# An attention of 16 units with the routed combination inside it: unrolled, heads scaled at the output sum, weight parts made under the experts

## The chip, the cores and the metric

One core of a Trainium2 chip runs the whole program. The metric is the device time of one execution in microseconds (us), lower is better. Engines: PE (TensorE), DVE (VectorE), ACT (ScalarE), POOL (GpSimd), SP (SyncE, which here only issues DMAs).

## The reference, cut to what matters

A vision-language decoder block of four parts, each added to a residual x of 1024 tokens (4 sequences of 256) by 256 features:

```python
x = x + tanh(g_xattn[0]) * fp8_product(layernorm(x), ctx)
x = x + tanh(g_ffn[0]) * moe32(layernorm(x))          # 32 experts, 4 per token, and a shared one
x = x + tanh(g_xattn[1]) * attention(layernorm(x), ctx)
x = x + tanh(g_ffn[1]) * moe8(layernorm(x))           # 8 experts, 2 per token, and a shared one
```

and of these the two that the change touches:

```python
# moe32: expert e works on a buffer of 256 slots
act = silu(buf[e] @ w1[e]) * (buf[e] @ w3[e]);  eo[e] = act @ w2[e]
routed[token] += eo[expert, slot] * share             # 4 times for each token
out = residual + routed + shared

# attention: 4 sequences, 16 query heads on 4 key heads of 128; 256 context keys and 256 own keys
q = rope(rms_norm(z @ Wq.T));  k = rope(rms_norm([ctx, z] @ Wk.T));  v = [ctx, z] @ Wv.T
attn = softmax(q @ k.T / sqrt(128)) @ v;  out = attn @ Wo.T
```

## The kernel before, in words

The program is a row of stages; each is one block with an instruction stream for every engine, and the streams wait for one another by semaphores. A stage ends when all its streams have ended. A product that must be exact to fp32 is made of fp32r parts: a high part (a rounded copy, made by ACT) and a low part (the difference, made by DVE or POOL), and three products: high by high, high by low, low by high.

**`stage_b_route`** (line 268) computes the routing and the shared expert, projects the context's keys and values, and loads the attention's weights wkv, wq and wo (5.2 MB) with three DMAs of SP.

**`stage_b_experts`** (line 521) runs the 32 experts. Expert e on PE is, in this order: `turn(e + 1)` (4 transposes of the next expert's slots x, L618), `up_proj(e)` (8 matmuls, L627), `down_proj(e - 1)` (L634). ACT copies the transposed slots to exT (L654) and makes the gate (L657); DVE multiplies (`hid`, L678) and copies the output. SP's step e loads the slots of expert e (L564, 256 KB, a ring of `RB = 4` buffers), and from the fifth step stores the output of expert e - 4 (L576) and loads the weights of expert e + 4 (`load_expert`, L517 and L518, a ring of `NB = 8`). The first and last 8 steps are unrolled, those between are a loop. POOL meanwhile finishes the context's keys in ctx_kv.

**`stage_b_combine`** (line 687) gathers the routed outputs of all 1024 tokens: for each of 8 tiles of 128 tokens 4 indirect DMAs on POOL (L717), each followed by a multiply-and-add into Z on DVE (L732), then a residual addition and the statistics, and for each half of the tiles a Newton iteration and the layer norm (L742). PE transposes the result (L750) to zT. SP stores ctx_kv to DRAM (kvbuf, 8 DMAs). ACT, DVE and POOL split the whole of wkv and wq in high and low parts (L756, L728, L721).

**`stage_c`** (line 784) is the attention in 16 units, one for each sequence and key head (4 query heads, 8 tiles of 128 queries by 512 keys). `over_units` runs unit 0, a loop of two units a round, and three units at the end. In unit u each of the 8 tiles t goes: `score` (PE, 3 matmuls), the maximum (DVE, L1115), the exponential with its row sum (ACT, L1024), the reciprocal of the sum and the division of the 128x512 tile by it (DVE `normalise`, L1122, L1124), four transposes (PE, L921), high part (ACT, L1030) and low part (DVE, L1130). After each 4 tiles come `values` (PE, 12 matmuls), a copy to oT (ACT, L1036), and `out_project` (PE, L941, fp32, with wo), whose 128x256 result is added to X in one instruction (DVE, L1138). The same steps carry the preparation of later units: `stage` loads zT for unit u + 2 and splits it (L1041, L842), `project` makes keys, values and queries (PE, into proj_bank), POOL turns and scales them (rope, L1196 to L1208), `newton` (DVE, L1100) gives their norm, `turn` transposes them (into turn_bank), and ACT and DVE split them again (L1017, L1109).

**`stage_d`** (line 1250), the second mixture of experts, is not touched.

## Time and profile before

| | us |
|---|---|
| median of 3 runs (lowest, highest) | 953.68 (952.80, 954.12) |
| the profiled execution, its own time | 952.96 |
| its span | 951.2 |
| first expert's up_proj starts | 141.22 |
| first gather of the combination | 251.22 |
| first exponential of the attention | 346.28 |
| last addition of the attention | 790.41 |
| PE, DVE, ACT, POOL busy in the span | 692.8, 634.4, 424.0, 439.0 |

The profiled execution's own time is 1.76 us more than its span, and 0.72 us under the median. Times inside the program are counted from the start of the span. Busy time is that in which an engine runs an instruction, waits excluded; a stage's end is read from the last instruction in it. The page shows PE's granted clock in tenths: 9 is 2.4 GHz (or nearly all of a slice at it), 5 is 1.2 GHz.

### The profile page before, as it was taken

The page shows a single profiled execution, that of the slowest core. Times are in us where ns is not written, and L with a number is a line of the kernel's source. Part 1 is how long each engine was busy: PE and PEld are TensorE (multiplying, and loading weights), DVE is VectorE, ACT ScalarE, POOL GpSimd, SP SyncE. Part 2 cuts the span into 40 slices and gives each one's busy share as a digit, 9 for nine tenths or more (in the row PEclk, how much of TensorE's full clock was granted, in tenths as well). Part 3 has the DMA queues.
Part 4 walks back from the last instruction along what each step waited for, and adds up shares of the span by engine and source line. Part 5 has one row for each costly group of instructions (what it writes and reads, how often), then busy time and mean ns, then how long its engine had stood idle before and what let it go on. Part 6 is the DMA issues. An engine that isn't in the chain of part 4 may idle for free. (4 is left out here: it accounts for less than half of the span.)

```text
span 951.2 us, 14045 instructions
## 1 busy us (share of the span) xinstructions
PE 692.8 (73%) x3542; PEld 548.9 (58%) x3542; DVE 634.4 (67%) x1417; ACT 424.0 (45%) x1170; POOL 439.0 (46%) x451
## 2 busy tenths in 40 slices
PE   1137939999300369889889888988988884758994
PEld 1124427778200257767777766767776663647993
DVE  5978312333367268888988888888888876645645
ACT  1012522222300356656666666676666552524421
POOL 1301743443477466655655655665565302640015
PEclk9966969999755679999999999999999997888997
DMA  8274236898263400000000000000000003441323
GB/s 351 112 250 151 100 112 194 270 286 249 96 197 116 160 22 24 24 23 22 19 3 22 22 22 22 22 0 22 22 22 12 1 1 121 141 155 39 117 91 121
DMA packets 65882, 89.35 MB, mean 94 GB/s; under 512 B 6432, under 2 KB 58288, under 8 KB 64560
## 3 DMA queue, kind: packets, MB, share of 16 engines
q1 hardware_dynamic: 57984, 72.72, 23.4%
q0 software_dynamic: 4608, 12.59, 4.1%
q10 hardware_dynamic: 3248, 3.54, 1.1%
q8 instruction: 19, 0.31, 0.1%
q14 instruction: 23, 0.19, 0.1%
HBM read 50.29 MB, written 34.34 MB: 89 GB/s over the span
## 5 line engine op out<-in xcount | busy, mean ns | idle before, releaser
L921 PE MATMUL prob_bank<-ident,prob 128*128 128x128 f32 x512 | 82.3, 284 | 47.4 <-DVE prob L1124 47.4
L921 PEld LDWEIGHTS prob_bank<-ident,prob 128*128 128x128 f32 x512 | 58.4, 142 | 84.0 <-DVE prob L1124 76.7
L1024 ACT ACTIVATE prob<-score_bank,neg_max 128x512 f32<-128x512 f32 x128 | 88.3, 690 | 24.4 <-DVE neg_max L1115 24.3
L1115 DVE TENSOR_REDUCE neg_max<-score_bank 128x1 f32<-128x512 f32 x128 | 87.2, 682 | 12.3 <-PE score_bank L912 12.2
L1124 DVE TENSOR_SCALAR prob<-prob,inv_total 128x512 f32<-128x512 f32 x128 | 90.4, 706 | 4.5
L1196 POOL TENSOR_TENSOR rope_c<-raw_q,cos_q 128x512 f32<-128x512 f32 x32 | 40.7, 1273 | 87.2 <-ACT raw_q L993 85.9
L627 PE MATMUL eup<-exT,w 128*128 128x256 f32 x256 | 62.3, 387 | 0.8 <-ACT exT L654 0.6
L352 POOL DMA_INDIRECT xbuf<-b_h,b_send x32 | 33.1, 1033 | 61.7 <-DVE b_send L490 52.2
L941 PE MATMUL out_bank<-wo,oT 128*128 (+1 forms) x256 | 60.7, 380 | 0.7 <-ACT oT L1036 0.7
L678 DVE TENSOR_TENSOR ehid<-eup,egate 128x256 f32<-128x256 f32 x32 | 13.6, 425 | 70.9 <-ACT egate L657 70.9
L1200 POOL TENSOR_TENSOR roped<-rope_c,rope_s 128x512 f32<-128x512 f32 (+1 forms) x48 | 57.2, 1192 | 3.8
L1385 POOL DMA_INDIRECT r_raw<-sorted_y,r_slot x16 | 16.4, 1028 | 81.8 <-DMA sorted_y<-ys 77.2
L1208 POOL TENSOR_TENSOR roped<-roped,nw_y 128x512 f32<-128x512 f32 (+1 forms) x48 | 45.4, 973 | 16.4 <-DVE nw_y L1104 16.4
L1030 ACT ACTIVATE probT1h<-prob_bank 128x512 fp32r<-128x512 f32 x64 | 38.3, 598 | 29.9 <-PE prob_bank L921 29.1
L627 PEld LDWEIGHTS eup<-exT,w 128*128 128x128 f32 x256 | 47.2, 194 | 7.0 <-issue 1.6
L941 PEld LDWEIGHTS out_bank<-wo,oT 128*128 128x128 f32 x256 | 46.1, 190 | 6.1 <-ACT oT L1036 1.1
L750 PE MATMUL c_ps<-ident,Z 128*128 128x128 f32 x16 | 3.9, 428 | 62.6 <-DVE Z L742 62.6
L657 ACT ACTIVATE egate<-eup 128x256 f32<-128x256 f32 x32 | 12.3, 384 | 76.7 <-PE eup L627 76.7
L1130 DVE TENSOR_TENSOR probT0l<-prob_bank,probT0h 128x512 fp32r<-128x512 f32 x64 | 43.9, 685 | 3.9 <-ACT probT0h L1030 2.3
L1030 ACT ACTIVATE probT0h<-prob_bank 128x512 fp32r<-128x512 f32 x64 | 38.3, 599 | 17.0 <-PE prob_bank L921 16.9
L717 POOL DMA_INDIRECT c_got<-ybuf,fetch x32 | 35.2, 1099 | 21.7 <-issue 21.7
L1130 DVE TENSOR_TENSOR probT1l<-prob_bank,probT1h 128x512 fp32r<-128x512 f32 x64 | 43.5, 679 | 0.8 <-ACT probT1h L1030 0.8
(419 smaller groups left out, 2141.0 us busy)
## 6 DMA issues: line engine op xcount, KB each, us to landing
xbuf<-zeros SPq DMA_DIRECT2D x8, 1024.0 KB, 16.6
w<-in_w SPq DMA_DIRECT2D x32, 256.0 KB, 3.3
ex<-xbuf SPq DMA_DIRECT2D x32, 256.0 KB, 3.7
ybuf<-ey SPq DMA_DIRECT2D x32, 256.0 KB, 3.0
r_raw<-in_expert_w SPq DMA_DIRECT2D x8, 608.0 KB, 3.9
w<-in_w SPq DMA_DIRECT2D x32, 128.0 KB, 4.0
kvbuf<-ctx_kv SPq DMA_DIRECT2D x8, 512.0 KB, 3.1
zs<-zT SPq DMA_DIRECT2D x16, 256.0 KB, 2.9
```

The costliest lines, as they stand in the source:

```text
L627: ins = pe.matmul(up[j % 2][:, m * CAP:(m + 1) * CAP], w13[j][:, c, m * FF0:(m + 1) * FF0], xT[j % 2][:, c, :], start=(c == 0), stop=(c == ...
L717: pool.indirect_dma_start(got[:, n % (RING * TOP0), :], None, k.ybuf, bass.IndirectOffsetOnAxis(ap=k.fetch[:, n:n + 1], axis=0), bounds_ch ...
L921: ins = pe.transpose(prob_bank[t % 2][:, c * P:(c + 1) * P], prob[t % 4][:, c * P:(c + 1) * P], k.ident[:, :])
L941: ins = pe.matmul(out_bank[:, 0:D], oT[r][:, h, :], k.wo[:, bass.ds((g * REP + h) * D, D)], start=(h == 0), stop=(h == REP - 1))
L1024: act.activation(prob[t % 4][:, :], score_bank[t % 2][:, :], ACT.Exp, bias=neg_max[:, t % 4:t % 4 + 1], accum_out=total[:, t % 4:t % 4 + 1 ...
L1030: act.activation(probT[r][0][:, :, t % REP, :], prob_bank[t % 2][:, :].rearrange("p (c q) -> p c q", c=4), ACT.Copy)\
L1115: dve.tensor_reduce(neg_max[:, t % 4:t % 4 + 1], score_bank[t % 2][:, :], AX, ALU.max, negate=True).then_inc(m.bias_ready, 1)
L1124: dve.tensor_scalar(p[:, :], p[:, :], inv_total[:, c], None, ALU.mult).then_inc(m.normed, 1)
L1130: dve.tensor_tensor(probT[r][1][:, :, t % REP, :], prob_bank[t % 2][:, :].rearrange("p (c q) -> p c q", c=4), hi.bitcast(F32), ALU.subtract)\
L1196: pool.tensor_tensor(rope_c[:, 0:w, :], x, c, ALU.mult)
L1200: pool.tensor_tensor(roped_x[j][:, :, :], rope_c[:, 0:w, :], rope_s[:, 0:w, :], ALU.add).then_inc(m.roped, 1)
L1208: pool.tensor_tensor(roped_x[j][:, :, :], roped_x[j][:, :, :], nw_y[:, lo:hi].unsqueeze(2).to_broadcast([P, hi - lo, HD]), ALU.mult)\
```

## The change

- **Weights.** The attention's weights lie in one array `wall` by key head (2560 columns for each: keys and values, queries, output), loaded by 4 DMAs in the routing stage; the context's projection waits for all four.
- **Under the experts.** In each of the first 8 experts' steps one piece (half a key head's weights, 128x1280) is split: ACT makes the high part behind its gate, DVE the low part behind its copy, and SP stores both, 1.31 MB, in the DRAM array `wparts`. The stores of ctx_kv go into this stage too.
- **Combination.** `stage_b_combine` is gone. The gathers of sequences 0 and 1 stand at the head of POOL's stream in the attention, those of 2 and 3 in units 0, 1, 4 and 5. The additions, statistics and layer norm of the next sequence (`prepare`) stand in DVE's stream in units 0 and 1, 4 and 5, 8 and 9. The transposed z is split once for each sequence.
- **Attention.** All 16 units are unrolled on every engine, with no loops. A unit's weight parts come from wparts by two DMAs (2.6 MB in all). The 128x512 division and its reciprocal for each tile are gone: once for 4 tiles DVE takes the reciprocals of 4 sums and scales them by the gate (`inverse`), and each head's output is scaled where it is added to X (`accumulate`: 8 instructions of 128x256 a unit where 2 were). `out_project` takes high and low parts of oT and of the weights, three products a head, and `o_low` on DVE makes the low part. `values` is spread over 4 steps. Projection and transposition share one bank, `pt_bank`.

The diff, cut to its core. Loads in the routing stage, and SP, ACT and DVE under the experts:

```diff
-            sp.dma_start(k.wkv[:, :].rearrange("p (c n) -> p c n", c=DK), a["wkvT"].rearrange("(c p) n -> p c n", p=P)).then_inc(wkv_in, 16)
-            sp.dma_start(k.wq[:, :].rearrange("p (c n) -> p c n", c=DK), a["wqT"].rearrange("(c p) n -> p c n", p=P)).then_inc(attention_in, 16)
-            sp.dma_start(k.wo[:, :].rearrange("p (h n) -> p h n", n=D), a["woT"].rearrange("(h p) n -> p h n", p=P)).then_inc(attention_in, 16)
+            for g in range(KVH):
+                sp.dma_start(k.wall[:, g, :], a["attention_w"][g]).then_inc(attention_in, 16)
             for j in range(NB):
                 load_expert(sp, k, a, j, j)
-            sp.wait_ge(attention_in, 32)
+            sp.wait_ge(attention_in, 16 * KVH)
...
+            def store_kv(i):
+                sp.wait_ge(ctx_step, i * 4 + 4)
+                sp.dma_start(kvbuf[:, bass.ds(i, 1)], k.ctx_kv[:, bass.ds(i, 1)]).then_inc(kv_stored, 16)
+
+            def store_piece(n):
+                sp.wait_ge(parts_lo, n + 1)
+                sp.dma_start(k.wparts[n // 2][:, :, n % 2 * PIECE:(n % 2 + 1) * PIECE], parts[n % 2][:, :, :].bitcast(F32)).then_inc(parts_stored, 16)
...
+                if is_piece(e) and e > 0:
+                    store_piece(e - 1)
+                if isinstance(e, int) and e == E0 - NB:
+                    store_piece(PIECES - 1)
+                if j == 6:
+                    store_kv(r * 2)
+                elif j == 2 and not (isinstance(r, int) and r == 0):
+                    store_kv(r * 2 - 1)
...
+            store_kv(NT - 1)
+            sp.wait_ge(parts_stored, 16 * PIECES)
+            sp.wait_ge(kv_stored, 16 * NT)
...
+                if is_piece(e):
+                    at_least(act, parts_stored, 16 * (e - 1))
+                    act.activation(parts[e % 2][:, 0, :], raw_piece(e), ACT.Copy).then_inc(parts_hi, 1)
...
+                    dve.wait_ge(parts_hi, e + 1)
+                    dve.tensor_tensor(parts[e % 2][:, 1, :], raw_piece(e), parts[e % 2][:, 0, :].bitcast(F32), ALU.subtract).then_inc(parts_lo, 1)
```

The steps of the attention on DVE, and the parts it calls:

```diff
+            def prepare(b, t):
+
+                i = TPB * b
+                if t < TILES:
+                    add_routed(i + t // TOP0, t % TOP0)
+                elif t == TILES:
+                    update_x(i)
+                    update_x(i + 1)
+                elif t == TILES + 1:
+                    norm_sums(i)
+                    norm_sums(i + 1)
+                elif t == TILES + 2:
+                    norm_stats(b)
+                elif t < TILES + 6:
+                    norm_newton(b, t - TILES - 3)
+                elif t == TILES + 6:
+                    norm_z(b)
...
+            def o_low(G):
+                dve.wait_ge(m.o_hi, G + 1)
+                dve.tensor_tensor(oT[G % 2][1][:, :, :].rearrange("p h q -> p (h q)"), o_bank[G % 2][:, :],
+                                  oT[G % 2][0][:, :, :].bitcast(F32).rearrange("p h q -> p (h q)"), ALU.subtract).then_inc(m.o_lo, 1)
+
+            def inverse(G):
+
+                dve.wait_ge(m.exp_done, REP * G + REP)
+                at_least(dve, m.acc_done, REP * (G - 1))
+                lo = REP * G % RING
+                dve.reciprocal(inv[G % 2][:, :], total[:, lo:lo + REP]).then_inc(m.inv_step, 1)
+                dve.wait_ge(m.inv_step, 2 * G + 1)
+                dve.tensor_scalar(inv[G % 2][:, :], inv[G % 2][:, :], k.tg[:, 2:3], None, ALU.mult).then_inc(m.inv_step, 1)
+
+            def accumulate(G, pair):
+                dve.wait_ge(m.out_done, 2 * G + pair + 1)
+                dve.wait_ge(m.inv_step, 2 * G + 2)
+                i = G // TPB // KVH * TPB + G % TPB
+                for h in (2 * pair, 2 * pair + 1):
+                    at_least(dve, m.acc_done, REP * G + h)
+                    dve.scalar_tensor_tensor(k.X[:, i, :], out_bank[:, h % 2 * D:(h % 2 + 1) * D], inv[G % 2][:, h:h + 1], k.X[:, i, :], ALU.mult, ALU.add)\
+                       .then_inc(m.acc_done, 1)
...
+            for t in range(TILES + 7):
+                prepare(0, t)
+            z_low(0)
             for part in range(3):
                 newton(0, part)
-            staged_lo(dve, 1)
-            values_lo(dve, 0, 0)
             for j in range(3):
-                turned_lo(0, 0, j)
-            maximum(0, 0)
-            maximum(0, 1)
-            normalise(0, 0)
-            over_units(dve, step)
-            prob_lo(UNITS - 1, TILES - 1)
-            accumulate(UNITS - 1, 0)
-            accumulate(UNITS - 1, 1)
+                turned_lo(0, j)
+            newton(1, 0)
+            maximum(0)
+            maximum(1)
+            for T in range(LAST):
+                u, t = T // TILES, T % TILES
+                if 1 <= T <= ALL:
+                    prob_low(T - 1)
+                if T >= 9 and T % 4 == 1 and (T - 9) // 4 < GROUPS:
+                    o_low((T - 9) // 4)
+                if t in (3, 5, 7) and u + 1 < UNITS:
+                    turned_lo(u + 1, t // 2 - 1)
+                if t == 0 and (u + 2) % KVH == 0 and u + 2 < UNITS:
+                    z_low((u + 2) // KVH)
+                if T + 2 < ALL:
+                    maximum(T + 2)
+                if T >= 9 and T % 4 == 1 and (T - 9) // 4 < GROUPS:
+                    inverse((T - 9) // 4)
+                if T >= 11 and T % 2 == 1 and (T - 11) // 4 < GROUPS:
+                    G = (T - 11) // 4
+                    accumulate(G, 0) if T == 4 * G + 11 else accumulate(G, 1)
+                if t == 7 and u + 2 < UNITS:
+                    newton(u + 2, 0)
+                if t in (0, 1) and u + 1 < UNITS:
+                    newton(u + 1, t + 1)
+                b = u // KVH + 1
+                if b < B and u % KVH < 2 and T % (2 * TILES) < TILES + 7:
+                    prepare(b, u % KVH * TILES + t)
```

The order of the attention on PE, SP and POOL:

```diff
+            turn_z(0)
             for j in range(3):
                 project(0, j)
             for j in range(3):
                 project(1, j)
                 turn(0, j)
-            score(0, 0, 0)
-            score(0, 0, 1)
-            over_units(pe, step)
-            out_project(UNITS - 1, 0)
-            values(UNITS - 1, (UNITS - 1) % 2, 1)
-            out_project(UNITS - 1, 1)
+            score(0)
+            score(1)
+            for T in range(LAST):
+                u, t = T // TILES, T % TILES
+                if T + 2 < ALL:
+                    score(T + 2)
+                if 5 <= T < 4 * GROUPS + 5:
+                    values((T - 5) // 4, (T - 5) % 4)
+                if T < ALL:
+                    turn_prob(T)
+                if T >= 10 and T % 2 == 0 and (T - 10) // 4 < GROUPS:
+                    G = (T - 10) // 4
+                    out_project(G, 0) if T == 4 * G + 10 else out_project(G, 1)
+                if t in (1, 3, 5) and u + 2 < UNITS:
+                    project(u + 2, t // 2)
+                if t in (2, 4, 6) and u + 1 < UNITS:
+                    turn(u + 1, t // 2 - 1)
+                if t == 7 and (u + 3) % KVH == 0 and u + 3 < UNITS:
+                    turn_z((u + 3) // KVH)
...
+            proj_weights(0)
+            proj_weights(1)
             keys(0)
-            stage(1)
-            over_units(sp, step)
+            out_weights(0)
+            out_weights(1)
+            proj_weights(2)
+            keys(1)
+            proj_weights(3)
+            for u in range(UNITS):
+                if u >= 2:
+                    out_weights(u)
+                if u + 4 < UNITS:
+                    proj_weights(u + 4)
+                if u + 2 < UNITS:
+                    keys(u + 2)
...
+            for u in range(UNITS - 1):
+                scale(u + 1, 0)
+                scale(u + 1, 1)
+                if u + 2 < UNITS:
+                    rope(u + 2, 0)
+                scale(u + 1, 2)
+                if u + 2 < UNITS:
+                    rope(u + 2, 1)
+                values_lo(u + 1)
+                b = u // KVH + 2
+                if b < B and u % KVH < 2:
+                    for n in range(TOP0):
+                        gather(b, u % KVH * TOP0 + n)
+                if u + 2 < UNITS:
+                    rope(u + 2, 2)
```

**SP at the start of the experts.** ex is the slots of an expert, wparts the store of a piece, ybuf the store of an output, w_0 a weight buffer. Before:

```order
L564 DMA ex<-xbuf 128x2x256 x5
L576 DMA ybuf<-ey 128x2x256
L517 DMA w_0<-in_w 128x2x256
L518 DMA w_0<-in_w 128x256
L564 DMA ex<-xbuf 128x2x256
```

and now:

```order
L583 DMA ex<-xbuf 128x2x256 x2
L578 DMA wparts<-e_parts 256x1x1280
L583 DMA ex<-xbuf 128x2x256
L578 DMA wparts<-e_parts 256x1x1280
L583 DMA ex<-xbuf 128x2x256
L578 DMA wparts<-e_parts 256x1x1280
L583 DMA ex<-xbuf 128x2x256
L603 DMA ybuf<-ey 128x2x256
L516 DMA w_0<-in_w 128x2x256
L517 DMA w_0<-in_w 128x256
```

The first five loads of slots stood in one run; now the third stands behind the store of piece 0, the fourth behind that of piece 1, and so on to the ninth.

**DVE in the attention.** Two tiles of the loop before (probT0l is the low part, neg_max the maximum, nw_ the Newton iteration of the next unit):

```order
L1130 TENSOR_TENSOR probT0l<-prob_bank,probT0h 128x4x128
L1113 REGISTER_ALU
L1115 TENSOR_REDUCE neg_max<-score_bank 128x1
L1122 RECIPROCAL inv_total<-total 128x1
L1124 TENSOR_SCALAR prob<-prob,inv_total 128x512
L60 TENSOR_TENSOR nw_t<-nw_y 128x10
L1096 REGISTER_ALU
L61 SCALAR_TENSOR_TENSOR nw_t<-nw_t,nw_v 128x10
L1096 REGISTER_ALU
L62 SCALAR_TENSOR_TENSOR nw_y<-nw_t,nw_y 128x10
L1096 REGISTER_ALU
```

and two tiles of a unit in which a sequence is prepared now:

```order
L1063 SCALAR_TENSOR_TENSOR Z<-c_got,share,Z 128x256
L1127 TENSOR_TENSOR probT0l<-prob_bank,probT0h 128x4x128
L1132 TENSOR_TENSOR oT0l<-o_bank,oT0h 128x512
L1121 TENSOR_REDUCE neg_max<-score_bank 128x1
L1140 RECIPROCAL inv<-total 128x4
L1142 TENSOR_SCALAR inv<-inv,tg 128x4
L1150 SCALAR_TENSOR_TENSOR X<-out_bank,inv,X 128x256 x2
L60 TENSOR_TENSOR nw_t<-nw_y 128x10
L61 SCALAR_TENSOR_TENSOR nw_t<-nw_t,nw_v 128x10
L62 SCALAR_TENSOR_TENSOR nw_y<-nw_t,nw_y 128x10
L1057 TENSOR_SCALAR nw_y<-nw_y 128x8
```

The division has left the tile; the low part of oT, the scaled sums of two heads and, in 8 steps of three units, an addition of a gathered tile have come into it.

## Rows read from the trace of the kernel before

**Rows 1.** The page: the span, and TensorE's granted clock in 40 slices (tenths).

```profile
span 951.2 us, 14045 instructions
...
PEclk9966969999755679999999999999999997888997
```

**Rows 2.** Windows: stretch, its us, busy PE PEld DVE ACT POOL, PEclk, DMA share, GB/s.

```profile
172.00:248.00 76.00, 72.96 (x368) 60.65 (x368) 26.37 (x47) 19.69 (x45) 25.77 (x26) 1.00 0.80 245
250.00:311.00 61.00, 1.97 (x8) 1.57 (x8) 39.51 (x88) 6.61 (x4) 43.99 (x33) 0.50 0.42 138
420.00:700.00 280.00, 249.07 (x1319) 197.66 (x1319) 235.65 (x500) 183.36 (x550) 165.58 (x180) 1.00 0.06 19
```

**Rows 3.** Timeline of SP, first experts: start us, duration us, engine, line.

```profile
136.55 4.28 SPq L564 DMA_DIRECT2D ex<-xbuf  x5
```

**Rows 4.** Timeline of PE, first experts; in brackets idle time before and its releaser.

```profile
141.22 3.45 PE L627 MATMUL eup<-exT,w 128*128 128x256 f32 x8
144.50 0.60 PE L618 MATMUL eturn<-ident,ex 128*128 128x128 f32 x4
145.72 1.97 PE L627 MATMUL eup<-exT,w 128*128 128x256 f32 x8 [0.62 <-ACT exT L654]
...
164.88 1.89 PE L627 MATMUL eup<-exT,w 128*128 128x256 f32 x8
```

**Rows 5.** Timeline of ACT, first expert.

```profile
144.70 0.38 ACT L657 ACTIVATE egate<-eup 128x256 f32<-128x256 f32 x1 [3.63 <-PE eup L627]
```

**Rows 6.** Groups by line of the last stage: busy us, mean ns.

```profile
L1607 DVE TENSOR_TENSOR r_ew_l<-r_raw,r_ew_h 128x1216 fp32r<-128x1216 f32 x7 | 9.9, 1413 | 0.0
...
L1525 ACT ACTIVATE r_ew_h<-r_raw 128x1216 fp32r<-128x1216 f32 x8 | 9.7, 1211 | 0.0
```

**Rows 7.** DMA issues of the whole run: KB each, median us from issue to landing.

```profile
r_raw<-in_expert_w SPq DMA_DIRECT2D x8, 608.0 KB, 3.9
w<-in_w SPq DMA_DIRECT2D x32, 128.0 KB, 4.0
...
zs<-zT SPq DMA_DIRECT2D x16, 256.0 KB, 2.9
...
xs<-sorted_z SPq DMA_DIRECT2D x23, 128.0 KB, 2.2
```

**Rows 8.** Timelines of POOL and DVE, combination and start of the attention.

```profile
251.22 1.08 POOL L717 DMA_INDIRECT c_got<-ybuf,fetch  x1 [12.26 <-issue]
```

```profile
265.25 2.05 DVE L732 SCALAR_TENSOR_TENSOR Z<-c_got,share,Z 128x256 f32<-128x256 f32 x4 [2.04 <-DMA c_got<-ybuf,fetch]
...
297.74 8.80 DVE L732 SCALAR_TENSOR_TENSOR Z<-c_got,share,Z 128x256 f32<-128x256 f32 x4 [2.09 <-DMA c_got<-ybuf,fetch]
...
310.15 1.38 DVE L742 TENSOR_SCALAR Z<-X,c_mv,c_rstd 128x256 f32<-128x256 f32 x4
318.09 0.69 DVE L842 TENSOR_TENSOR z_part_l<-zs,z_part_h 128x512 fp32r<-128x512 f32 x1 [6.56 <-ACT z_part_h L1041]
```

**Rows 9.** Timelines of ACT and DVE: first exponential, a unit's start, the last addition.

```profile
346.28 0.69 ACT L1024 ACTIVATE prob<-score_bank,neg_max 128x512 f32<-128x512 f32 x1
```

```profile
404.39 0.51 DVE L1100 TENSOR_SCALAR nw_v<-ssq 128x10 f32<-128x10 f32 x1
```

```profile
740.55 0.31 DVE L1100 TENSOR_SCALAR nw_v<-ssq 128x10 f32<-128x10 f32 x1
```

```profile
790.41 0.48 DVE L1138 SCALAR_TENSOR_TENSOR X<-out_bank,tg,X 128x256 f32<-128x256 f32 x1 [5.01 <-PE out_bank L941]
```

**Rows 10.** Groups by line in the attention: busy us, mean ns, idle time before.

```profile
L1124 DVE TENSOR_SCALAR prob<-prob,inv_total 128x512 f32<-128x512 f32 x128 | 90.4, 706 | 4.5
...
L921 PE MATMUL prob_bank<-ident,prob 128*128 128x128 f32 x512 | 82.3, 284 | 47.4 <-DVE prob L1124 47.4
...
L1122 DVE RECIPROCAL inv_total<-total 128x1 f32<-128x1 f32 x128 | 19.5, 153 | 4.9 <-ACT prob L1024 4.2
...
L1138 DVE SCALAR_TENSOR_TENSOR X<-out_bank,tg,X 128x256 f32 (+1 forms) x32 | 15.3, 478 | 10.3 <-PE out_bank L941 10.3
```

576 lines of the change are left out of this document (239 added, 337 removed).

## The prediction

> **What bounds the kernel now.** I read the page first, for the shape of the run. The span is 951.2 us and TensorE's granted clock is at 9 nearly everywhere, with a hole at 5 in slices 11 to 13, between the experts and the attention [rows 1]. The windows give each stretch its own limit [rows 2]. Under the experts (172 to 248) PE is busy 72.96 of 76 us, and the DMA engines 0.80 of the time: PE sets the pace, and the transfers have little room. In the combination (250 to 311) PE works 1.97 of 61 us; POOL's gathers and the chain behind them set the time. In the attention (420 to 700) PE is busy 249.07 of 280 us and DVE 235.65, so both stand near the bound, and a wait between them decides. The group of PE's transposes names that wait: 47.4 us idle, nearly all put down to the division L1124 [rows 10], 3.0 us for each of 16 units. The timelines give the landmarks: the first expert starts at 141.22, the eighth at 164.88 [rows 4], gathers at 251.22 [rows 8], the first exponential at 346.28, the last addition at 790.41; DVE's start of a unit goes from 404.39 to 740.55 in 12 units, 28.0 us each [rows 9].
>
> **Weights in the routing stage.** The same 5.2 MB in four DMAs instead of three, ahead of their use; nothing.
>
> **Under the experts.** DVE and ACT are busy 26.37 and 19.69 of 76 us [rows 2], so the pieces as work would fit: a piece is 1280 columns, and instructions of 1216 take 1211 ns (ACT) and 1413 ns (DVE) [rows 6], so 1.27 and 1.49 us. What counts is where the store stands. SP ran ahead before: five loads of slots in one run [rows 3]. Now the load for expert e + 2 stands behind the store of piece e, and that store waits for the low part. PE must transpose expert e + 2 before it may start up_proj(e + 1). So a closed chain appears: up_proj(e), gate, high part, low part, store, slots of e + 2, their transposition, up_proj(e + 1). Its links, at PE's higher clock: 1.97 [rows 4] + 0.38 [rows 5] + 1.27 + 1.49 + the transfers + 0.60 [rows 4]. The transfers: 608 KB land in 3.9 us and 256 KB in 2.9 [rows 7], 352 KB for one more microsecond; 1280 KB then take 3.9 + 1.9 = 5.8, and 256 KB of slots behind them 0.7 more, 6.5. That they do wait behind them is what the weights show: 128 KB issued just behind 256 KB land in 4.0 us, where 128 KB alone land in 2.2 [rows 7]. The cycle is 12.2 us. PE idles two thirds of it, and up_proj after a long pause took 3.45 us instead of 1.97 (first row of [rows 4]); with that, and transposes at 1.05, it is 14.1. I take 13.3: most pauses are of the length ahead of the slow first one. Before, a step took (164.88 - 141.22) / 7 = 3.4. Seven cycles (pieces 0 to 6 hold back the slots of experts 2 to 8): 7 x 9.9 = **+69**. The last piece and the 8 stores of ctx_kv, 4.2 MB, come into a stretch whose DMA engines are 0.80 busy: 0 if they find gaps, 12 if none (4096 KB / 352); I take **+4**. Bounds of the chain: if the slots needn't wait behind the store's bytes, the transfers are 0.4 of issue and 2.9 [rows 7], the cycle 9.0, and the term 7 x 5.6 = +39; at most 7 x 10.7 = +75.
>
> The Trainium skill (DMA: Bandwidth & Descriptors, "Queues, rings and completion order") says that one issuer's descriptors are consumed in ring order on each engine, which speaks against this change as the row does; by the fit in SBUF — State Buffer ("The DMA setup-cost knee"), an estimate, the piece would land in 5.0 us instead of 5.8 and the seven cycles would give 6 us less.
>
> **Combination.** Before, z of the first unit was split at 318.78 (318.09 + 0.69), after 32 gathers, and with a load of zT in between. Now only tiles 0 and 1 are needed. Tile 1's additions started at 265.25 and took 2.05 [rows 8]; from the last addition (297.74 + 8.80 = 306.54) to the end of z (310.15 + 1.38) it was 5.0 for four tiles, 4.3 for two; transposes, high and low part add some 2.3 (0.60 x 2 for PE at its slow clock, two instructions of the size of L842). That is 274, so 44 us earlier. From there to the first exponential it was 27.5 us (346.28 - 318.78); I add 4, as projection and transposition now share one bank and each must wait for the other's copy, and as unit 1's Newton stands ahead of the first maximum. **-40**, between -46 (none of the 4) and -33 (the gathers, and two DMAs of 1.57 MB of parts, delay each other by 7). The first gathers keep their start behind the experts' end: what moves that end is in the term above.
>
> **A unit of the attention.** The division goes: 706 and 153 ns for each of 128 tiles [rows 10], 6.9 us a unit. Six more additions to X at 0.48 are +2.9, two low parts of oT (the size of L842, 0.69) +1.4, two pairs of short instructions at 0.15 +0.6: DVE falls by 2.0 from 235.65 / 280 x 28.0 = 23.6 us a unit to 21.6. PE was busy 249.07 / 280 x 28.0 = 24.9 and changes little. The wait of 3.0 us for the division disappears; what is late next is PE's own row of work, at 25.0. Spreading `values` and the shared bank's order move small waits both ways: I take 25.5, for 8 regular units. In units 0, 4 and 8 DVE gets 8 additions of 0.51 and in 1, 5 and 9 the rest of a sequence's preparation: the residual additions, statistics, Newton iteration and z that took 4.3 above, and the split of z (0.69). The additions share memory with POOL's instructions: four took 8.80 us where they take 2.05 [rows 8]. I count 0.25 of waiting each, so +6.1, 27.7 of DVE's own time, 29.5 a unit at 0.94 busy; the three units with the layer norm, whose many short instructions each wait for the one before, I take at the same. Sum: 8 x 25.5 + 6 x 29.5 - 4.5 (unit 0 has nothing to project yet) + 22.5 + 18.5 (the last two prepare less and less) + 8 (the last group's product and sums) = 425.5, against 790.9 - 346.3 = 444.6 before: **-19**. Bounds: all 16 units at PE's 25.0, and the 8 at the end, are 408, so -36; nothing gained and the preparing units longer, +5. Unrolling by itself: the units outside the loop at the end go at 28.0 as well [rows 9]; nothing. The 2.6 MB a unit in 25 us are hidden: the engines are 0.06 busy there [rows 2].
>
> **Sum** against the profiled execution: 952.96 + 69 + 4 - 40 - 19 = **967 us**. That execution is 0.7 under the median of the runs shown, which is within what runs differ by. A difference under 0.2% (1.9 us) can't be told from none.
>
> **Rivals.**
> 1. *The store doesn't hold the slots back* (other side). For it: the profile shows no store this large ahead of a load in this kernel, and the rows of 4.0 and 2.2 come from loads. Then +39 + 4 - 40 - 19 gives 937. It decides at a cycle of 11.3 us: under that the whole change is faster.
> 2. *No chain at all*, because the slots come early by a path I overlook: +4 - 40 - 19, 898. Against: the order of SP's queue is plain.
> 3. *DVE stays the bound in the attention.* If each of the 24 additions in units waits out a whole POOL operation (8.80 for four is 1.7 of waiting each, against my 0.25), they cost 24 x 1.45 = 35 more at most, of which the rest of a unit hides some; with half of it the attention gains nothing: 967 + 19 = 986. For it: the one place where additions meet a POOL operation shows it in full. Against: POOL is busy 165.58 of 280 us here, in pieces of 1.2 us, not 8.8.
> 4. *The attention runs at PE's bound*, -36: 950.
>
> The Trainium skill (SBUF — State Buffer, "SBUF: two separate sides") describes rival 3 as an exclusive lock: a DVE instruction with two inputs in SBUF and a GpSimd one that reads SBUF exclude each other for a whole instruction. The row of 8.80 agrees.
>
> **How the numbers follow.** My forecast has a chance of 0.50, rival 1 0.18, rival 2 0.04, rival 3 0.15, rival 4 0.13. The range reaches from rival 1 with a little less of the chain, 935, to 990, rival 3 with the coldest cycle's 4 us; outside are rival 2 and the tails. The likeliest case's own range is 955 to 978. Faster: rivals 1 and 2, and half of rival 4, 0.28; within 0.2%: 0.05; slower: 0.67.
>
> **What would show it.** Under the experts: PE with eight bursts 12 to 14 us apart from 141 on, idle before each transposition and released by the DMA of ex; SP's store of wparts 3 to 4 us behind each up_proj; a granted clock below 1 there; then steps of 3.2 again. The ninth expert some 73 us later than before, the first gather near 324. The first exponential about 55 us behind the first gather. Units of 25 to 26 us where nothing is prepared, 29 to 30 in the six others, PE no longer waiting for a division. Wrong would be: bursts closer than 11 us (rival 1), additions of over 1 us in the attention (rival 3), or an attention over 440 us long.

## The result, and the profile after

The changed kernel takes 987.1 us (median of 4 runs, 984.56 to 987.68) against 953.9 for the kernel before (4 runs): a ratio of 1.0342, 95% interval 1.0319 to 1.0365. It is slower by 33 us. The forecast was 967, which is 13 us slower than before: the direction was as forecast, the size was not, and the likeliest case ended at 978. The profiled execution took 984.56 us with a span of 982.8, 31.6 more than before.

From the page of the changed kernel: the span, TensorE's granted clock and the DMA share in 40 slices.

```profile
span 982.8 us, 13112 instructions
...
PEclk9557966676999755899998999999999997798997
DMA  8282213545998671224334223223331112350433
```

A hole in the clock now lies under the first experts (slices 6 to 9, counted from 0); the one behind the experts is still there, but shorter (slices 13 to 15, where it was 11 to 14). The DMA engines, 0.06 busy in the attention before, mostly work there at 0.2 to 0.4. Windows of the changed kernel (us, busy PE, PEld, DVE, ACT, POOL, granted clock, DMA share, GB/s): the first eight experts, the others, a regular unit.

```profile
140.00:238.00 98.00, 34.86 (x112) 27.35 (x111) 17.77 (x20) 14.74 (x22) 10.67 (x10) 0.69 0.43 150
245.00:325.00 80.00, 71.12 (x363) 59.83 (x363) 25.66 (x46) 20.17 (x46) 29.33 (x30) 1.00 0.88 287
...
707.80:733.40 25.60, 23.95 (x142) 19.96 (x141) 21.09 (x46) 18.06 (x55) 14.19 (x18) 1.00 0.33 114
```

Under the first eight experts PE is busy 34.86 of 98 us at a granted clock of 0.69, and the DMA engines 0.43 of the time: nothing is full, so it is a chain of waits. SP's timeline at the second piece, and the one store of ctx_kv that stands in the chain (start, duration in us):

```profile
160.46 0.54 SPq L578 DMA_DIRECT2D wparts<-e_parts  x1
161.04 0.61 SPq L583 DMA_DIRECT2D ex<-xbuf  x1
...
215.46 0.61 SPq L574 DMA_DIRECT2D kvbuf<-ctx_kv  x1
```

PE's timeline; in brackets the idle time ahead and what ended it:

```profile
140.69 3.04 PE L657 MATMUL eup<-exT,w 128*128 128x256 f32 x8
...
154.38 2.95 PE L657 MATMUL eup<-exT,w 128*128 128x256 f32 x8
...
166.67 1.12 PE L648 MATMUL eturn<-ident,ex 128*128 128x128 f32 x4 [8.48 <-DMA ex<-xbuf]
...
208.63 3.13 PE L657 MATMUL eup<-exT,w 128*128 128x256 f32 x8
...
223.76 3.62 PE L657 MATMUL eup<-exT,w 128*128 128x256 f32 x8
...
238.05 3.62 PE L657 MATMUL eup<-exT,w 128*128 128x256 f32 x8
```

and ACT's and DVE's in the second of these steps:

```profile
157.37 0.38 ACT L687 ACTIVATE egate<-eup 128x256 f32<-128x256 f32 x1 [11.58 <-PE eup L657]
157.65 1.26 ACT L690 ACTIVATE e_parts<-wall 128x1280 fp32r<-128x1280 f32 x1
```

```profile
158.94 1.49 DVE L718 TENSOR_TENSOR e_parts<-wall,e_parts 128x1280 fp32r<-128x1280 f32 x1
```

This is the predicted chain, link by link: up_proj at 154.38, the gate at 157.37, the high part to 158.91, the low part to 160.43, the store's issue at 160.46, the load of slots at 161.04, the transposition at 166.67, the next up_proj at 167.58. From 140.69 to 238.05 there are seven cycles in 97.4 us, 13.9 each. Two are the longest. The one from 208.63 to 223.76, 15.1 us, has a store of ctx_kv ahead of the slots (row at 215.46). The next, 14.3 us, has none, but PE had been idle for 10.2 us ahead of it and took 3.62 us for up_proj instead of 3.1.

From the first gather to the attention's first exponential, POOL's, DVE's and ACT's timelines:

```profile
333.88 1.10 POOL L1195 DMA_INDIRECT c_got<-ybuf,fetch  x1 [0.55 <-issue]
```

```profile
357.97 0.69 DVE L1092 TENSOR_TENSOR z_part0l<-pt_bank,z_part0h 128x512 fp32r<-128x512 f32 x1 [1.84 <-ACT z_part0h L947]
...
392.89 0.36 DVE L1053 TENSOR_SCALAR nw_v<-ssq 128x10 f32<-128x10 f32 x1 [0.47 <-ACT squares L971]
...
394.18 1.11 DVE L60 TENSOR_TENSOR nw_t<-nw_y 128x10 f32<-128x10 f32 x1
...
396.68 1.29 DVE L1121 TENSOR_REDUCE neg_max<-score_bank 128x1 f32<-128x512 f32 x2
```

```profile
397.41 0.69 ACT L993 ACTIVATE prob<-score_bank,neg_max 128x512 f32<-128x512 f32 x1 [2.63 <-DVE neg_max L1121]
```

The last additions of the attention, and two regular units (DVE, the low part of the keys opens each):

```profile
824.22 1.00 DVE L1150 SCALAR_TENSOR_TENSOR X<-out_bank,inv,X 128x256 f32<-128x256 f32 x2 [1.76 <-PE out_bank L912]
```

```profile
707.81 0.69 DVE L1116 TENSOR_TENSOR kT0l<-pt_bank,kT0h 128x512 fp32r<-128x512 f32 x1 [0.28 <-ACT kT0h L985]
...
733.43 0.69 DVE L1116 TENSOR_TENSOR kT1l<-pt_bank,kT1h 128x512 fp32r<-128x512 f32 x1 [0.29 <-ACT kT1h L985]
```

Put side by side with the rows of before, every stretch has its own balance, and they add up to the 31.6 us of the spans:

| stretch | before | after | measured | forecast |
|---|---|---|---|---|
| first up_proj | 141.22 | 140.69 | -0.5 | 0 |
| first to eighth up_proj [rows 4] | 23.7 | 97.4 | +73.7 | +69 |
| eighth up_proj to first gather [rows 4, 8] | 86.3 | 95.8 | +9.5 | +4 |
| first gather to the split of z [rows 8] | 67.6 | 24.8 | -42.8 | -44 |
| split of z to the first exponential [rows 8, 9] | 27.5 | 38.8 | +11.2 | +4 |
| attention to its last addition [rows 9] | 444.6 | 427.8 | -16.8 | -19 |
| the last mixture of experts | 160.3 | 157.6 | -2.7 | 0 |

The head of the program varies from run to run: other kernels with the same code up to the attention had their first gather at 336.9 to 339.3 in their profiles, where this one has 333.9. So effects in the attention are read below from the split of z on, besides the medians. "Behind the split of z" counts there from the start of that DVE instruction (357.97; the table counts from its end, 358.66). In the changed kernel the first exponential is 39.4 us behind it and the end of the attention 467.3.

That stretch varies too. The edits e1 to e4 below leave the attention's instructions as they are, and in their traces its end is 465.5 to 469.6 us behind the split of z. The first exponential comes 39.4 us behind it in e2 and e4, and 37.5 in e1 and e3. PE's granted clock differs with it: 66 matmuls between the split and the first exponential take PE 23.27 us at 0.50 in the changed kernel, 19.48 at 0.64 in e1, and took 15.82 at 0.76 before:

```profile
318.78:346.28 27.50, 15.82 (x66) 12.14 (x66) 10.55 (x22) 12.80 (x45) 20.51 (x24) 0.76 0.37 125
```

```profile
358.66:397.41 38.75, 23.27 (x66) 16.57 (x66) 9.66 (x24) 13.19 (x53) 24.20 (x29) 0.50 0.20 71
```

```profile
338.66:375.51 36.85, 19.48 (x66) 13.88 (x66) 10.31 (x25) 13.20 (x52) 24.23 (x29) 0.64 0.19 70
```

The -2.7 of the last mixture of experts is of the same kind: with the same instructions it takes 157.2 to 160.7 us in the traces of e1 to e6.

### The profile page after: what moved, and what is told of

Same layout as the page of the kernel before. It is cut to its first block and busy times, and to the rows that moved or that the text cites. A ratio compares the mean times of both kernels' runs of the same rounds, so it can differ in the third digit from the quotient of the medians.

```text
span 982.8 us, 13112 instructions
## 1 busy us (share of the span) xinstructions
PE 698.6 (71%) x3670; PEld 567.2 (58%) x3670; DVE 614.6 (63%) x1384; ACT 423.1 (43%) x1160; POOL 398.6 (41%) x438
## 5 line engine op out<-in xcount | busy, mean ns | idle before, releaser
L648 PE MATMUL eturn<-ident,ex 128*128 128x128 f32 x128 | 24.1, 322 | 87.2 <-DMA ex<-xbuf 87.0
L887 PE MATMUL prob_bank<-ident,prob 128*128 128x128 f32 x512 | 78.2, 276 | 0.0
L887 PEld LDWEIGHTS prob_bank<-ident,prob 128*128 128x128 f32 x512 | 65.4, 143 | 18.1 <-issue 0.8
L648 PEld LDWEIGHTS eturn<-ident,ex 128*128 128x128 f32 x128 | 17.3, 162 | 95.9 <-DMA ex<-xbuf 94.4
L657 PE MATMUL eup<-exT,w 128*128 128x256 f32 x256 | 71.5, 430 | 0.9 <-ACT exT L684 0.7
L624 POOL TENSOR_TENSOR ctx_c<-ctx_kv,cos_c 128x512 f32<-128x512 f32 (+1 forms) x8 | 11.6, 1444 | 146.2 <-ACT exT L684 146.2
L1150 DVE SCALAR_TENSOR_TENSOR X<-out_bank,inv,X 128x256 f32<-128x256 f32 x128 | 61.4, 480 | 6.2 <-PE out_bank L912 3.9
L657 PEld LDWEIGHTS eup<-exT,w 128*128 128x128 f32 x256 | 54.0, 222 | 9.7 <-issue 1.8
L1220 POOL TENSOR_TENSOR roped<-rope_c,rope_s 128x512 f32<-128x512 f32 (+1 forms) x48 | 53.0, 1104 | 3.8
L1127 DVE TENSOR_TENSOR probT1l<-prob_bank,probT1h 128x512 fp32r<-128x512 f32 x64 | 44.1, 689 | 14.8 <-ACT probT1h L999 13.9
L999 ACT ACTIVATE probT1h<-prob_bank 128x512 fp32r<-128x512 f32 x64 | 38.4, 599 | 20.8 <-PE prob_bank L887 19.8
L971 ACT ACTIVATE squares<-raw_q 128x128 bf16<-128x128 f32 x128 | 37.7, 303 | 0.2
```

Source lines behind the costliest of these rows:

```text
L648: ins = pe.transpose(turned[j % 2][:, n * P:(n + 1) * P], x[j % RB][:, n % 2, (n // 2) * P:(n // 2) * P + P], k.ident[:, :])
L657: ins = pe.matmul(up[j % 2][:, m * CAP:(m + 1) * CAP], w13[j][:, c, m * FF0:(m + 1) * FF0], xT[j % 2][:, c, :], start=(c == 0), stop=(c == ...
L887: ins = pe.transpose(prob_bank[T % 2][:, c * P:(c + 1) * P], prob[T % 4][:, c * P:(c + 1) * P], k.ident[:, :])
L971: ins = act.activation(squares[:, i, :], x, ACT.Square, accum_out=ssq[:, i:i + 1])
L999: act.activation(probT[G % 2][0][:, :, T % REP, :], prob_bank[T % 2][:, :].rearrange("p (c q) -> p c q", c=4), ACT.Copy).then_inc(m.prob_h ...
L1127: dve.tensor_tensor(probT[G % 2][1][:, :, T % REP, :], prob_bank[T % 2][:, :].rearrange("p (c q) -> p c q", c=4), hi.bitcast(F32), ALU.sub ...
```

## The experiments

All are edits of the changed kernel (987.1 us). The ratio is to the kernel before, run beside it on the same chip; times from different chips are compared by their ratios.

**e1: the slots ahead of the store's bytes.** SP still waits for the low part, but then issues the slots first.

```diff
+                if is_piece(e) and e >= 2:
+                    sp.wait_ge(parts_lo, e - 1)
           sp.dma_start(x[j % RB][:, :, :], xrows[e]).then_inc(x_landed[j % RB], 16)
+                if is_piece(e) and e >= 2:
+                    store_piece(e - 2)
...
-                if is_piece(e) and e > 0:
+                if isinstance(e, int) and e == PIECES - 1:
               store_piece(e - 1)
```

> The changed kernel, with SP's wait for a piece's low part left where it is, but the load of the next slots issued ahead of the piece's store instead of behind it (six of the seven links; the last stays). Theory (the chain over SP's queue: wait for the low part, then 1.31 MB, then the slots): only the store's bytes leave the link, so six of the seven cycles fall from 13.9 us to between 9 and 10.5, and the whole from 987 to between 958 and 967. Rival 1 (the slots never waited behind the store's bytes, only for the wait): cycles stay at 13.9 and the time at 987. Rival 2 (the work of the pieces on ACT and DVE sets the step): 987 too.

Measured: 966.56 us, ratio 1.0132 (1.0089 to 1.0175). SP's and PE's timelines:

```profile
157.80 0.38 SPq L585 DMA_DIRECT2D ex<-xbuf  x1
158.22 0.54 SPq L578 DMA_DIRECT2D wparts<-e_parts  x1
```

```profile
151.27 3.40 PE L661 MATMUL eup<-exT,w 128*128 128x256 f32 x8
...
160.67 1.12 PE L652 MATMUL eturn<-ident,ex 128*128 128x128 f32 x4 [5.13 <-DMA ex<-xbuf]
161.58 3.37 PE L661 MATMUL eup<-exT,w 128*128 128x256 f32 x8
```

Six of the seven cycles take 10.2 us, the unchanged one 13.8. From the slots' issue to their transposition it is 2.9 us (157.80 to 160.67), where it was 5.6 behind the store (161.04 to 166.67). So a load does stand behind the bytes of the store ahead of it in SP's queue, and that order alone was worth 3.7 us a cycle. The Trainium skill (DMA: Bandwidth & Descriptors, "Queues, rings and completion order") has each DMA engine consume one issuer's descriptors in ring order; these rows agree with it.

**e2: the store three steps later.** The same work and bytes, but SP hardly stands still for a low part. The stores of pieces 6 and 7 both stand at expert 24, so the first eight steps hold six stores instead of seven.

```diff
-                if is_piece(e) and e > 0:
-                    store_piece(e - 1)
+                if is_piece(e) and e >= 3:
+                    store_piece(e - 3)
+                if isinstance(e, int) and e == PIECES - 1:
+                    store_piece(e - 2)
           if isinstance(e, int) and e == E0 - NB:
+                    store_piece(PIECES - 2)
               store_piece(PIECES - 1)
```

> The changed kernel, with each piece's store issued three steps later on SP, so that SP never waits for a low part that isn't long made; the work of the pieces, their bytes and their places on ACT and DVE are the same (pieces 6 and 7 are stored at expert 24). Theory: the chain is cut, and what is left is the transfers: a step moves 1.31 MB of parts and 0.9 MB of slots, outputs and weights, at 350 KB/us 6.3 us, so the eighth expert starts some 42 us after the first instead of 97, and the whole takes 930 to 940. Rival (the work of the pieces, or their bytes, are the cost whatever the order): above 970.

Measured: 933.89 us, ratio 0.9786 (0.9754 to 0.9818). This edit alone makes the change a gain, of 2.1%. Windows of the first eight and the other experts:

```profile
141.00:188.60 47.60, 33.91 (x126) 26.39 (x125) 18.95 (x23) 16.67 (x24) 10.69 (x10) 0.80 0.81 298
190.00:275.00 85.00, 72.94 (x366) 61.42 (x365) 25.68 (x46) 20.17 (x46) 29.52 (x30) 0.98 0.86 287
```

The eighth up_proj starts 47.6 us behind the first (188.59), 6.8 a step where it was 3.4 before the change, and the DMA engines are now 0.81 busy there: the chain is gone, and what is left is mostly the transfers. SP still waits for a low part twice, at piece 0 and at piece 5 (stored two steps late only), and the step behind piece 5 is the longest, 9.0 us. The pieces' instructions were not the cost: they are all still there.

**e3: the parts made in the routing stage.** 16 pieces of 640 columns with a ring of three buffers.

```diff
+            for n in range(PIECES):
+                sp.wait_ge(parts_lo, n + 1)
+                sp.dma_start(k.wparts[n // 4][:, :, n % 4 * PIECE:(n % 4 + 1) * PIECE], parts[n % RP][:, :, :].bitcast(F32)).then_inc(parts_stored[n % RP], 16)
...
+                if n + RP < PIECES:
+                    piece_hi(act, n + RP)
...
+            for n in range(6, PIECES):
+                piece_lo(dve, n)
```

> The changed kernel, with all weight parts made and stored in the routing stage instead of under the experts: 16 pieces of 640 columns, high parts between ACT's copies of the context's projection, low parts on DVE, which is idle there from 104 to 136 us, stores on SP, where the DMA engines are 0.25 to 0.29 busy. Theory: the routing stage ends 0 to 4 us later (the 10.5 MB take 30 us at 350 KB/us, from 98 on), the experts go at 3.2 to 3.4 us each from the first, and the whole takes 905 to 915. Rival (the routed stage has no room, since the indirect stores of POOL share the DMA engines): the stage ends 15 us later and the whole takes 920 or more.

Measured: 919.36 us, ratio 0.9638 (0.9602 to 0.9674), 4 us more than the upper end expected. SP's stores, and windows of the routing stage and of the experts:

```profile
99.93 34.20 SPq L360 DMA_DIRECT2D wparts<-b_parts  x16
143.11 4.31 SPq L603 DMA_DIRECT2D ex<-xbuf  x5
```

```profile
108.00:118.00 10.00, 7.50 (x17) 2.68 (x16) 5.71 (x9) 7.01 (x25) 8.17 (x7) 1.00 1.00 365
...
172.00:248.00 76.00, 66.22 (x341) 56.10 (x340) 23.57 (x43) 18.98 (x44) 24.71 (x25) 1.00 0.88 283
```

The DMA engines are full from 108 us to the end of the stores (first window), since POOL's indirect stores of the slots share them, and the stage ends 7 us later (the first up_proj at 147.80). Behind that the experts run near PE's pace again (busy 66.22 of 76 us, 72.96 before), at 0.88 DMA share: 119.2 us from the first up_proj to the first gather, where the changed kernel has 193.2 and the one before 110.0. So both theory and rival had a part: there is room, but 7 us short of enough.

**e4: no stores of ctx_kv under the experts.** Keys and values of the context are stored in the routing stage, before the keys' norm and turn, so the attention works on other keys, with the same instructions.

```diff
+            for i in range(NT):
+                sp.wait_ge(ctx_copied, 2 * i + 2)
+                sp.dma_start(k.kvbuf.rearrange("p (t g d) -> p t g d", t=NT, g=KVH)[:, i], k.ctx_kv[:, i]).then_inc(kv_early, 16)
...
-                if j == 6:
-                    store_kv(r * 2)
-                elif j == 2 and not (isinstance(r, int) and r == 0):
-                    store_kv(r * 2 - 1)
```

> The changed kernel, with the context's keys and values stored in the routing stage, as soon as they are projected, instead of under the experts; the keys stored are those before their norm and turn, so the attention works on other keys (all its instructions are the same). It prices the eight stores of 512 KB under the experts. Theory: the experts' second part, from the eighth on, has 8.6 us of waits for slots; they fall to 3 or less, one of the seven links loses 1.5, and the whole takes 977 to 982. Rival (the waits there are the gathered bytes of piece 7 and ordinary): 985 or more.

Measured: 978.37 us, ratio 1.0259 (1.0227 to 1.0291). PE's timeline at the last cycle and in the later part:

```profile
221.86 3.26 PE L656 MATMUL eup<-exT,w 128*128 128x256 f32 x8
...
235.43 3.31 PE L656 MATMUL eup<-exT,w 128*128 128x256 f32 x8
...
295.99 0.86 PE L647 MATMUL eturn<-ident,ex 128*128 128x128 f32 x4 [3.63 <-DMA ex<-xbuf]
```

All seven cycles are now 13.2 to 13.7, 94.9 us in sum, 2.5 less than in the changed kernel. Behind the eighth expert the waits for slots are 5.5 us instead of 8.6, not the 3 expected; 3.6 of them are one wait, at the store of the last piece (row at 295.99). At the same store the changed kernel waits 1.6 us, as its other waits fall elsewhere, so the two prices can't be had apart. Together: the stores of ctx_kv cost 2.5 us in the chain and 3.1 behind it, and with them gone the last piece costs 3.6.

**e5: the Newton part behind the maxima.**

```diff
-            newton(1, 0)
       maximum(0)
       maximum(1)
+            newton(1, 0)
```

> The changed kernel, with the first part of unit 1's Newton iteration behind the first two maxima instead of ahead of them, nothing else. It stands on DVE at 392.9 to 396.7 us in the changed kernel's trace, between the last low part of the queries and the first maximum. Theory (it holds back the first exponential): 3 to 4 us less, 983 to 984. Rival (PE's score or the exponential's table would hold it anyway): no difference.

Measured: 986.36 us, ratio 1.0324 (1.0300 to 1.0347), which overlaps with that of the changed kernel. ACT's timeline:

```profile
396.02 1.28 ACT L993 ACT_TABLE_LOAD   x1
397.31 0.69 ACT L993 ACTIVATE prob<-score_bank,neg_max 128x512 f32<-128x512 f32 x1
```

From the split of z (363.28) the first exponential comes 34.0 us later instead of 39.4, and the attention ends 5.9 sooner behind it (461.4 instead of 467.3). But most of that is not the edit's. The edit changes nothing of what PE does ahead of the first scores, and yet PE's granted clock is 0.74 in this stretch, and its transposition at 388.41 takes 0.63 us instead of 1.09:

```profile
363.97:397.31 33.34, 17.44 (x66) 12.46 (x66) 8.29 (x21) 13.20 (x52) 22.38 (x27) 0.74 0.24 82
```

```profile
388.41 0.63 PE L870 MATMUL pt_bank<-ident,roped 128*128 128x128 f32 x4 [0.78 <-ACT raw_q L961]
```

The exponential now waits for the load of its own table, which ACT starts at 396.02. In the changed kernel that load ends at 394.77 and the exponential starts at 397.41, so the edit could bring it forward by 2.6 us there, an estimate. The medians show 0.7, the ratios 1.7, and neither is told from no change: the 3 to 4 expected is not borne out.

**e6: own banks for the first unit's transpositions.**

```diff
+        turn_bank = lambda n, j: o_bank[j % 2] if n == 0 else pt_bank
...
-                at_least(pe, m.t_lo, 3 * (n - 1) + j)
+                if n > 1:
+                    at_least(pe, m.t_lo, 3 * (n - 1) + j)
...
-                pe.wait_ge(m.proj_copied, min(3 * (n + 1) + j + 1, 3 * UNITS))
+                if n > 0:
+                    pe.wait_ge(m.proj_copied, min(3 * (n + 1) + j + 1, 3 * UNITS))
```

> The changed kernel, with unit 0's three transposed tiles put into the banks of the attention's output (idle until then) instead of the bank they share with the projections, so that neither has to wait for the other's copies before the first unit; PE's order is the same. In the trace of the changed kernel PE waits 1.5 us for the low part ahead of two projections of unit 1, and 0.8 for the projection's copy ahead of two transpositions. Theory (the shared bank is a serial chain): 3 to 5 us less, 982 to 984. Rival (POOL's scaling holds the transpositions anyway): no difference.

Measured: 981.23 us, ratio 1.0272 (1.0244 to 1.0300): 0.7% under the changed kernel's ratio. PE's timeline ahead of the first score:

```profile
380.74 0.69 PE L873 MATMUL o_bank<-ident,kv_in 128*128 128x128 f32 x2 [4.79 <-POOL roped L1231]
...
383.87 0.60 PE L873 MATMUL o_bank<-ident,roped 128*128 128x128 f32 x4
...
386.94 0.39 PE L882 MATMUL score_bank<-kT0l,qT0h 128*128 128x512 f32 x1
```

PE goes through with one wait of 0.34 us where it had two of 1.5 and two of 0.8, 4.6 in all. Its granted clock is 0.76 from 380.5 to 386.6 us, where it is 0.50 in the changed kernel from 377 to 391: the second set of transposes takes 0.60 us instead of 1.09, and scores 0.39 instead of 0.63. The first exponential comes 31.5 us behind the split of z, and the attention ends 7.9 sooner behind it. By the ratios the edit is worth 6.7 us, and the intervals don't overlap. The waits are 4.2 of the 7.9 us; the rest goes with the clock. That the clock rises because the waits are gone is not shown: in e5 it rose in the same place with the waits there.

**e7: the division back.** Reciprocal and division of each tile stand again ahead of its transposition; the sums of heads are scaled by the gate alone, by as many instructions as in the changed kernel.

```diff
+                dve.reciprocal(inv_total[:, t:t + 1], total[:, T % RING:T % RING + 1]).then_inc(m.inv_ready, 1)
+                dve.wait_ge(m.inv_ready, T + 1)
+                dve.tensor_scalar(prob[t][:, :], prob[t][:, :], inv_total[:, t:t + 1], None, ALU.mult).then_inc(m.normed, 1)
...
-                pe.wait_ge(m.exp_done, T + 1)
+                pe.wait_ge(m.normed, T + 1)
```

> The changed kernel, with the reciprocal and the division of each 128x512 tile back on DVE ahead of its transposition, as before the change; the sums of heads are then scaled by the gate alone, by as many instructions as in the changed kernel. Theory (the division was DVE's load and PE's wait): DVE has 21.1 us a unit in 25.6 and gets 8 x (0.15 + 0.5 to 0.7) = 5.2 to 6.8 more, so DVE bounds the unit at 27 to 29 us, and the whole takes 1010 to 1045. Rival (the units got shorter by the unrolled order and the spread values, and the division would fit in DVE's gaps): under 1000.

Measured: 1034.31 us, ratio 1.0814 (1.0782 to 1.0847). A regular unit, as a window and by the low parts of the keys that open it:

```profile
759.90:787.50 27.60, 25.04 (x141) 19.88 (x140) 25.63 (x63) 18.07 (x55) 14.82 (x18) 1.00 0.23 78
```

```profile
773.43 0.67 DVE L1119 TENSOR_TENSOR kT1l<-pt_bank,kT1h 128x512 fp32r<-128x512 f32 x1
...
801.02 0.67 DVE L1119 TENSOR_TENSOR kT0l<-pt_bank,kT0h 128x512 fp32r<-128x512 f32 x1
```

A regular unit takes 27.6 us instead of 25.6, with DVE busy 25.63 of them instead of 21.09, and the longest preparing one 33.2 instead of 30.6. The attention from its first exponential to its end grows from 427.8 to 472. So the division was DVE's load in the unit, and the new order has no gap in which it would have hidden. A regular unit with the division still takes 0.4 less than the 28.0 of before. From the first gather to the end of the attention e7 takes 534.3 us, the kernel before 539.7 and the changed kernel 491.3: of the 48.4 us gained there, 43 hang on the division.

**e8: all together, with unit 1's projections moved.** The parts in the routing stage, three of their low parts sooner, e5, e6, and besides, with ACT's copies and its first exponential in the same order:

```diff
-            for j in range(3):
+            for j in range(2):
           project(1, j)
+            for j in range(3):
           turn(0, j)
       score(0)
       score(1)
+            project(1, 2)
```

> All that helped together, for a version that beats both kernels: parts made in the routing stage as in e3, with the first three low parts ahead of DVE's additions there (the stores then start some 9 us earlier; the experts should start at 141 to 144 instead of 147.8), the Newton part behind the maxima, own banks for unit 0's transpositions, and on PE and ACT the projections of unit 1 ahead of these, but its last one behind the first two scores. Theory: 919 less 4 to 7 less 4 less 4 to 9, 900 to 907. Rival (the DMA engines are full in the routing stage, and the stores gain nothing by starting earlier): 908 to 913.

Measured: 914.42 us, ratio 0.9563 (0.9531 to 0.9595), 7 us over the upper end expected; the first up_proj starts at 146.75, where 141 to 144 was expected. The first exponential comes 26.9 us behind the split of z, 12.5 less than in the changed kernel, but the attention ends only 6.0 sooner. My reading: what follows is set by when unit 1's tiles are ready, and its last projection now comes behind two scores.

**e9 and e10: the same without that move,** e10 with the three low parts sooner in the routing stage, e9 without.

> e3 (parts made in the routing stage) with own banks for unit 0's transpositions and the Newton part behind the maxima, but with PE's and ACT's order of the changed kernel, so that unit 1's last projection stands ahead of unit 0's last transposition. In e8 the first exponential came 12.5 us sooner behind the split of z, and the attention ended only 6.0 sooner, since unit 1's own tiles came late. Theory (what counts is when unit 1's tiles are ready, not the first exponential): the attention ends 7.5 to 10 us sooner behind the split of z than in the changed kernel, and the whole takes 908 to 913. Rival (e8's order is as good): 914 or more.

> e9 with the first three low parts in the routing stage made ahead of DVE's additions there, as in e8. Theory: SP's stores start 7 us sooner, but the DMA engines are full from then on (0.91 of the time in e8) with POOL's stores among them, and the stage ended as late; no difference to e9 beyond 2 us. Rival (the earlier start helps and e8 lost it elsewhere): 4 to 7 us under e9.

Measured: e9 914.02 us, ratio 0.9551 (0.9521 to 0.9580); e10 910.82 us, ratio 0.9527 (0.9502 to 0.9552). The attention ends 9.0 and 8.8 us sooner behind the split of z than in the changed kernel, as expected. The times don't decide it: e9's median is a microsecond over the 913 expected and at the rival's 914, and e8, e9 and e10 aren't told apart by their ratios. e10 differs from e8 by the move alone, and its attention ends 2.9 us sooner; traces of one code differ by as much, so the reading given under e8 is likely but not shown. SP's stores and the routing stage's window, of e10:

```profile
92.90 39.20 SPq L360 DMA_DIRECT2D wparts<-b_parts  x16
141.69 4.39 SPq L603 DMA_DIRECT2D ex<-xbuf  x5
```

```profile
98.00:138.00 40.00, 30.50 (x68) 11.75 (x66) 19.02 (x29) 26.65 (x93) 28.80 (x28) 0.97 0.91 328
```

Against e9 the stores start 5.5 us sooner (92.90, e9: 98.37) and take 39.2 us instead of 34.0, and the slots' loads begin no sooner (141.69, e9: 141.54). So the earlier start gives nothing: the DMA engines are 0.91 busy in the 40 us of the window. Both kernels beat the one before by 4.5 to 4.7%, and the changed kernel by 7.6 to 7.9%, by their ratios.

## Why the prediction was right, and where it was wrong

**The mechanism that makes the change slower was the one forecast.** The closed chain over SP's queue is in the trace link by link, so rival 2 is out. e2 cuts it and takes 53 us off the time. e1 shows that of its two parts (SP's wait, and the bytes ahead of the slots) the bytes are worth 3.7 us a cycle; from there to e2's 6.8 it is 3.4 more. The pieces landed in 5.6 us (median), where the row had given 5.8. Rival 1, the slots not held back by the store's bytes, falls with e1, which had to be made for the kernel to behave so. Its cycle of 9.0 was too short besides, as e1's is 10.2: it counted PE at its higher clock, where PE, idle for 5 us ahead of each transposition, took 3.4 us for up_proj.

**The combination** (-44 to the split of z, measured -42.8), **the regular unit** (25.5, measured 25.6) and **the attention** (-19, measured -16.8) came out nearly as worked. (The working of the combination ends at 273.9 us, which is 44.9 earlier and not 44.) The preparing units were forecast at 29.5 each; they and those behind them took 25.6 to 30.6, as the extra spreads over three units. Where sequence 2 is prepared the units of 26.9, 30.6 and 28.9 us are 9.5 over three regular ones, where 8 was forecast; where sequence 3 is, it is 5.2. Rival 3, additions that wait out POOL's operations, is out:

```profile
L1063 DVE SCALAR_TENSOR_TENSOR Z<-c_got,share,Z x32: 474/485/1384, 344.3 to 645.1; 128x256 f32<-128x256 f32 x32
```

The median addition takes 485 ns, the longest 1384. Rival 4, an attention at PE's bound (-36), is out too, with -16.8.

**What failed is the size of the sum: +14 forecast, +31.6 in the spans.** Five terms were short in one direction, by 20.8 us, and only the head and the last mixture of experts went the other way, by 3.2:

- *The split of z to the first exponential: "I add 4"; measured +11.2.* This is the largest miss, and the failed step: with the combination it makes -31.6, outside the bounds of -46 to -33. I had seen two causes, the shared bank and the Newton part ahead of the maximum, but put 4 on both without working them out. The waits at the bank are 4.6 us, and the Newton part takes DVE 3.8 us ahead of the first maximum, as its short instructions take up to 1.1 us there, where others of the same form take 0.17. The third cause I didn't have: PE is busy 7.5 us longer with the same number of matmuls, as the granted clock was 0.50 and not the 0.76 of before. The three overlap and don't add up. By the ratios e6 takes 6.7 us away; e5's 1.7 isn't told from none. How much of the clock is the change's own stays open: with the same code it was 0.50 in three traces (e2, e4 and the changed kernel) and 0.64 in e1 and e3, where the term is +9.3.
- *The chain: 13.3 a cycle, measured 13.9.* The undisturbed cycle is 13.2 to 13.7 (e4); the rest, 2.5 us over the seven, goes with the stores of ctx_kv. One of them stands in the queue here (the cycle of 15.1), and the cycle behind it is longer with PE's colder start. I had taken these stores for filling gaps.
- *The last piece and the stores of ctx_kv: "+4" within 0 to 12; measured +8.2 to the end of the last down_proj* and 1.3 more to the first gather. e4 prices the stores of ctx_kv there at 3.1, and the last piece, once they are gone, at 3.6. The bound of 12 counts the stores of ctx_kv alone (4096 KB); the last piece's 1280 KB are 3.6 more at the same rate.
- *The attention:* 2.2 less gained than forecast, in small parts of both signs (the two sequences above, and 0.1 in each regular unit).
- *The combination:* 1.2 less.

The range of 935 to 990 held the time and the direction was right; the likeliest case's own range of 955 to 978 didn't hold it. That it held the time owes something to luck: it was drawn to take in the rivals, and what filled it were misses of the terms.

## What to carry to other kernels

A large store that waits for fresh work must not stand in a queue ahead of a load that the next step needs: store with a lag, or in a stage whose transfers are light. From the first up_proj to the first gather the change costs 83 us as it stands (193.2 against 110.0), 32 with the lag (e2), and 9 with the pieces made in the routing stage, which then ends 7 us later (e3). Cost a chain of short waits at the clock and at the instruction times that the engines have while they wait, not at those of full flow. When a start-up is shortened, look for what the second unit waits for: in e8 the first exponential came 12.5 us sooner and the end only 6.0. And look at the granted clock on both sides before giving a difference to an edit: e5's 5.9 us were mostly the clock.

## What was not expected of the hardware

Short DVE instructions in the attention lose time to POOL beyond those with two tiles in SBUF. From the groups by line of the changed kernel, 420 to 800 us (busy us, mean ns):

```profile
L1142 DVE TENSOR_SCALAR inv<-inv,tg 128x4 f32<-128x4 f32 x29 | 18.9, 650 | 1.0
...
L1053 DVE TENSOR_SCALAR nw_v<-ssq 128x10 f32<-128x10 f32 x14 | 13.4, 955 | 0.0
```

The scaling of 4 reciprocals takes 0.23 us in some places and up to 1.18 in others, a mean of 650 ns for 128x4; the one at 523.61 us in the trace lasted 1.16 us and ended within 0.02 us of POOL's 128x512 addition that began at 523.45. Three of the Newton part's (at 392.89, 393.29 and 394.18, of 0.36, 0.65 and 1.11 us) ended 0.03 to 0.04 us behind a POOL instruction as well. The 29 of this row cost 12 us of DVE's time over 0.23 each. The reciprocal just ahead of it takes 0.17 in the same places. The Trainium skill (SBUF — State Buffer, "SBUF: two separate sides") lets such a lock fall on DVE instructions with two inputs in SBUF or in a two-port mode; these rows agree, if the scaling runs in such a mode, which no run here shows.
